# Cross-attention: longer bursts of scores and values on TensorE, group outputs in two PSUM banks, last round summed on VectorE

## The edit

The order of TensorE's work within a round changes from eight bursts of two score units and two value units to six: scores in bursts of 3, 3, 2, 3, 3, 2 units, with values in bursts of 2, 2, 2, 4, 4, 2 units behind them. Each score unit now waits for the exponential that frees its own banks, and values wait for the exponential of their pair. The outputs of successive groups go to two banks in turn, and the denominators of a group are computed into the bank of its own output, once this has been copied out. In the last round of the last group VectorE adds all 16 units, and no DMA follows.

```diff
--- before.py
+++ after.py
@@ -580,8 +580,8 @@
         last_total = m.sb("last_total", [P, J, T])
         bv = m.sb("bv", [P, G])
         s_ps = [m.ps(f"sps{i}", [P, 2, T]) for i in range(3)]
-        o_ps = m.ps("ops", [P, T])
-        d_ps = m.ps("dps", [P, T])
+
+        o_ps = [m.ps(f"ops{i}", [P, T]) for i in range(2)]
         q_loaded = [m.sem(f"q_loaded{i}") for i in range(2)]
         k_loaded = [[m.sem(f"k_loaded{i}{h}") for h in range(2)] for i in range(2)]
         v_loaded = [m.sem(f"v_loaded{i}") for i in range(2)]
@@ -597,6 +597,8 @@
         SUM_CREDIT = BY_DMA
 
         FINISH = 10
+
+        BURSTS = ((3, 2), (3, 2), (2, 2), (3, 4), (3, 4), (2, 2))
         SUMS = BY_DMA
 
         def place(u):
@@ -686,6 +688,9 @@
                 for n in range(BG):
                     for i in range(ROUNDS):
                         at = n * ROUNDS + i
+                        if at == BG * ROUNDS - 1:
+
+                            break
                         pool.wait_ge(exp_done, (at + 1) * (2 * UNITS))
                         if i:
                             pool.wait_ge(gathered, at * 16)
@@ -694,7 +699,7 @@
                         pool.dma_start(last_total[:, :, :].rearrange("p j t -> p (j t)"),
                                        pr[:, NP - 2:NP, :, :].rearrange("p u e t -> p (u e t)"),
                                        accum_op=ALU.add if i else ALU.bypass).then_inc(gathered, 16)
-                pool.wait_ge(gathered, BG * ROUNDS * 16)
+                pool.wait_ge(gathered, (BG * ROUNDS - 1) * 16)
 
             @block.tensor
             def _(pe):
@@ -724,19 +729,19 @@
                     for e in range(2):
                         j = pair * 2 + e
                         rows = slice(j * HD, (j + 1) * HD)
-                        last = pe.matmul(o_ps[rows, :], v[:, s, t, rows], pr[:, place(u), e, :],
+                        last = pe.matmul(o_ps[r][rows, :], v[:, s, t, rows], pr[:, place(u), e, :],
                                          start=opens, stop=False, skip_group_check=True)
                     last.then_inc(pv_done, 1)
 
                 def finish_sums(n, r):
 
-                    pe.wait_ge(summed, (n + 1) * (ROUNDS * SUMS) + SUM_CREDIT)
-                    pe.wait_ge(gathered, (n + 1) * (ROUNDS * 16))
-                    if not is_group(n, 0):
-                        pe.wait_ge(den_inverted, n * QUARTERS)
+                    last = int(is_group(n, BG - 1))
+                    pe.wait_ge(summed, (n + 1) * (ROUNDS * SUMS) + last * (2 * UNITS - BY_DMA) + SUM_CREDIT)
+                    pe.wait_ge(gathered, ((n + 1) * ROUNDS - last) * 16)
+                    pe.wait_ge(o_copied, n + 1)
                     for opens, part in ((True, total[:, r, :, :]), (False, last_total)):
                         for j in range(J):
-                            mm = pe.matmul(d_ps[j * HD:(j + 1) * HD, :], ones[:, 0:HD], part[:, j, :],
+                            mm = pe.matmul(o_ps[r][j * HD:(j + 1) * HD, :], ones[:, 0:HD], part[:, j, :],
                                            start=opens, stop=False, skip_group_check=True)
                     mm.then_inc(den_done, 1)
 
@@ -749,16 +754,22 @@
                         elif following is not None:
                             scores(u - 2 * UNITS, following[0], loads + 1, following[1])
 
-                    for u in range(0, 2 * UNITS, 2):
-
-                        pe.wait_ge(exp_done, n * NU + i * (2 * UNITS) + (u + 2))
-                        next_scores(u + 3)
-                        next_scores(u + 4)
-                        if first and u == 0:
-                            if not is_group(n, 0):
-                                pe.wait_ge(o_copied, n)
-                        values(u, r, loads, first and u == 0)
-                        values(u + 1, r, loads, first and u == 0)
+                    def exponentials(count):
+                        pe.wait_ge(exp_done, n * NU + i * (2 * UNITS) + count)
+
+                    ahead, u = 3, 0
+                    for made, taken in BURSTS:
+                        for v in range(ahead, ahead + made):
+                            exponentials(1 + max(k for k in range(v) if SLOTS[k % (2 * UNITS)] == SLOTS[v % (2 * UNITS)]))
+                            next_scores(v)
+                        ahead += made
+                        if first and u == 0 and n >= 2:
+                            pe.wait_ge(den_inverted, (n - 1) * QUARTERS)
+                        for v in range(u, u + taken):
+                            if v % 2 == 0:
+                                exponentials(v + 2)
+                            values(v, r, loads, first and v < 2)
+                        u += taken
                         if first and not is_group(n, 0) and u == FINISH:
                             finish_sums(n - 1, 1 - r)
 
@@ -780,7 +791,7 @@
             def _(act):
                 def take_outputs(n):
                     act.wait_ge(pv_done, (n + 1) * NU + PV_CREDIT)
-                    act.activation(ot[:, n, :], o_ps[:, :], ACT.Copy).then_inc(o_copied, 1)
+                    act.activation(ot[:, n, :], o_ps[n % 2][:, :], ACT.Copy).then_inc(o_copied, 1)
 
                 for n in range(BG):
                     for i in range(ROUNDS):
@@ -809,7 +820,7 @@
                         part = slice(i * (T // QUARTERS), (i + 1) * (T // QUARTERS))
                         if i == 0:
                             dve.wait_ge(den_done, n + 1)
-                        dve.reciprocal(inv[:, part], d_ps[:, part]).then_inc(den_inverted, 1)
+                        dve.reciprocal(inv[:, part], o_ps[r][:, part]).then_inc(den_inverted, 1)
                     if i == QUARTERS and tile == 6:
                         dve.wait_ge(o_copied, n + 1)
                         dve.wait_ge(den_inverted, (n + 1) * QUARTERS)
@@ -824,7 +835,7 @@
                     to = total[:, n % 2, :, :]
                     for i in range(ROUNDS):
                         at = n * ROUNDS + i
-                        for u in range(BY_DMA):
+                        for u in range(2 * UNITS if at == BG * ROUNDS - 1 else BY_DMA):
 
                             part = to[:, u % PAIRS * 2:u % PAIRS * 2 + 2, :]
                             dve.wait_ge(exp_done, at * (2 * UNITS) + (u + 1))
```

## The program it belongs to

```python
B, T, D, DC, NKV, NH, HD = 2, 512, 512, 384, 8192, 16, 32
def cross_attention(x, context, Wq, bq, Wk, bk, Wv, bv, Wo, bo):
    q = (x @ Wq.T + bq).reshape(B, T, NH, HD)
    k = (context @ Wk.T + bk).reshape(B, NKV, NH, HD)
    v = (context @ Wv.T + bv).reshape(B, NKV, NH, HD)
    attn = softmax(einsum('bihd,bjhd->bhij', q, k) / sqrt(HD), axis=-1)
    out = einsum('bhij,bjhd->bihd', attn, v).reshape(B, T, D)
    return out @ Wo.T + bo

x = x + cross_attention(layernorm(x), ctx_768, ...)
x = x + gated_self_attention(layernorm(x), ...)
x = x + quantised_feed_forward(layernorm(x), ...)
```

## Baseline

| | us |
|---|---|
| median of 3 runs | 2586.35 |
| lowest, highest | 2585.82, 2586.7 |
| the profiled execution: its own time | 2587.63 |
| the profiled execution: span in the trace | 2585.7 |
| PE (TensorE matmul) busy | 2372.3 (92%) |
| DVE (VectorE) busy | 2267.8 (88%) |
| ACT (ScalarE) busy | 1998.3 (77%) |
| POOL (GpSimd) busy | 304.3 (12%) |
| mean granted TensorE clock | 0.959 |

### One profiled run, no edit

How to read it: one execution, slowest core, us unless ns; L and a number is a source line. 1 busy time by engine, 2 the same in 40 slices (tenths; PEclk the granted TensorE clock), 3 DMA queues, 4 the chain that set the end, 5 groups by cost and what they waited for, 6 DMA issues and landing times. The chain is left out here.

```text
span 2585.7 us, 38436 instructions
## 1 busy us (share of the span) xinstructions
PE 2372.3 (92%) x12100; PEld 1168.9 (45%) x12103; DVE 2267.8 (88%) x2233; ACT 1998.3 (77%) x2205; POOL 304.3 (12%) x318
## 2 busy tenths in 40 slices
PE   6999999979999994999999999999999997939696
PEld 3655555545555551333333333333333334723272
DVE  3799999999999997999999999999999996780487
ACT  3788888868888884898989898989899882348274
POOL 1122212222222201200000000000000002001000
PEclk9999999989999995999999999999999998969897
DMA  4334334333334324788878887888878774557000
GB/s 187 122 136 156 122 134 155 137 120 125 134 137 155 122 98 122 185 186 195 182 194 187 192 185 192 189 197 180 190 190 186 177 155 128 195 170 176 1 1 33
DMA packets 222990, 389.46 MB, mean 151 GB/s; under 512 B 22945, under 2 KB 121505, under 8 KB 213665
## 3 DMA queue, kind: packets, MB, share of 16 engines
q1 hardware_dynamic: 213680, 321.26, 41.3%
q0 software_dynamic: 9216, 67.11, 14.0%
HBM read 205.71 MB, written 115.47 MB: 124 GB/s over the span
## 5 line engine op out<-in xcount | busy, mean ns | idle before, releaser
L795 ACT ACTIVATE a_pr<-a_sps 128x1024 f32<-128x1024 f32 x1024 | 992.7, 1022 | 132.6 <-PE a_sps L714 131.1
L835 DVE TENSOR_TENSOR a_total<-a_pr,a_total 128x1024 f32<-128x1024 f32 x880 | 1015.4, 1227 | 35.7 <-ACT a_pr L795 34.9
L383 ACT ACTIVATE c_copied<-c_sps 128x1024 bf16<-128x1024 f32 x640 | 634.7, 1024 | 161.2 <-PE c_sps L442 147.3
L714 PE MATMUL a_sps<-a_qs,a_ks 98*128 98x512 f32 x2048 | 615.0, 422 | 15.6 <-DMA a_ks<-keys_low 11.3
L714 PEld LDWEIGHTS a_sps<-a_qs,a_ks 98*128 98x128 f32 x2048 | 345.9, 188 | 489.3 <-ACT a_pr L795 428.3
L727 PE MATMUL a_ops<-a_pr,a_v 128*32 128x512 f32 x4096 | 546.5, 606 | 0.1
L480 DVE TENSOR_REDUCE c_direct<-c_sps 128x2 f32<-128x1024 f32 x384 | 459.5, 1216 | 22.6 <-PE c_sps L442 21.2
L489 DVE TENSOR_TENSOR c_top<-c_copied,c_top 128x2048 bf16<-128x2048 bf16 x300 | 364.0, 1214 | 0.7 <-ACT c_copied L383 0.7
L416 PE MATMUL c_pps<-context_parts,context_wk 128*128 128x512 f32 x1152 | 335.2, 418 | 20.6 <-DVE c_kl L474 14.0
L422 PE MATMUL c_pps<-context_wv,context_parts 128*128 128x512 f32 x1152 | 336.0, 418 | 0.0
L442 PE MATMUL c_sps<-c_kh,context_qh 32*128 32x512 f32 x2048 | 292.4, 503 | 28.3 <-DVE c_direct L480 24.9
(11 more groups left out here) (195 smaller groups left out, 1342.0 us busy)
## 6 DMA issues: line engine op xcount, KB each, us to landing
a_ks<-keys_high SPq DMA_DIRECT2D x512, 128.0 KB, 3.3
a_last_total<-a_pr POOLq DMA_DIRECT2D x64, 1024.0 KB, 8.1
keys_high<-c_kh SPq DMA_DIRECT2D x32, 1024.0 KB, 4.4
keys_low<-c_kl SPq DMA_DIRECT2D x32, 1024.0 KB, 6.7
values<-c_vs SPq DMA_DIRECT2D x32, 1024.0 KB, 8.0
a_ks<-keys_low SPq DMA_DIRECT2D x256, 128.0 KB, 3.5
a_v<-values SPq DMA_DIRECT2D x128, 256.0 KB, 4.9
context_cx<-in_context SPq DMA_DIRECT2D x32, 768.0 KB, 4.2
```

What stands on the lines that cost most here:

```text
L383: act.activation(copied[:, a // 2 % 2, a % 2, :], s_ps[SLOTS[s * NS + n]][:, :, :].rearrange("p e k -> p (e k)"), ACT.Copy).then_inc(s_cop ...
L714: last = pe.matmul(s_ps[SLOTS[u]][:, e, :], ks[:, s, j, t * P:(t + 1) * P], qs[:, r, j, :], start=True, stop=True)
L795: act.activation(pr[:, place(u), :, :], s_ps[SLOTS[u]][:, :, :], ACT.Exp).then_inc(exp_done, 1)
L835: dve.tensor_tensor(part, pr[:, place(u), :, :], part, ALU.add).then_inc(summed, 1)
```

## Measured

Faster: a run takes 1.3% less time than it did.

The changed kernel takes 2553.05 us (2552.12 to 2556.63) against 2586.52 us before; the ratio is 0.987, with a 95% interval of 0.9857 to 0.9884. The spans of the two profiled executions are 2550.3 and 2585.7 us.

What follows compares the result with a forecast made beforehand. The prediction took TensorE to bound the attention stage. From 2586.35 us it took 31 us for the 64 rounds and 5.6 us for the end, giving 2550 us, range 2541 to 2564 us.

Steps and rivals of the forecast that it cites:

- What sets the pace: Attention stage: TensorE is the limit, busy 199.55 of 200 us at granted clock 1.00; VectorE is busy 192.36 of 200 us.
- 0.32 us for a pair of turns: TensorE in a round: going from scores to values and back costs 0.32 us; six pairs instead of eight save 0.64 us.
- The one wait in a round: Third score of a round's second burst: TensorE waits about 0.15 us for an exponential, making the round 16.47 us.
- 31 us from 64 rounds: Attention rounds: each of 64 gets about 0.49 us shorter, from 16.96 to 16.47 us, 31 us in all.
- The second output bank: Each group of the attention stage: a second bank removes a wait of a few tenths of a microsecond.
- The end: Last round: sixteen VectorE additions at 1.14 us take 18.3 us, against 24.1 us until the sums start; about 5.6 us less.
- The slower case: Bursts of three scores expose the exponentials' latency: round 17.4 us, 23 us more, 2609 us; chance 0.04 of over 0.2% slower.

## Review

### Why the prediction was right

- **What sets the pace.** The forecast took TensorE as the limit of the attention stage although VectorE was almost as busy. This was right for all rounds but the first two: with 1.9 us of VectorE's work a round taken away the ordinary round (one with no turn from one group to the next in it) stayed at 16.47 us, and with half an exponential taken away it fell only by the one wait that the exponential caused. In the second round ScalarE did wait 0.71 us for VectorE, and with the shorter additions the first two rounds took 2.1 us less.
- **The cause of the gain, and the main cause of the result: fewer turns between scores and values on TensorE.** The forecast read 0.32 us for a pair of turns as what was left of the 2.12 us for two units, after 0.86 us for the values and 0.94 us for the scores. With eight, seven and six bursts a round took 16.96, 16.81 and 16.47 us; with the wait of 0.17 us set aside that is 0.32 and 0.34 us for each pair of turns. With only the bursts put back to eight of two score units and two value units, the kernel took 2577.62 us, against 2553.05 us changed and 2586.52 us before: 24.6 of the 33.5 us are theirs.
- **What a turn is.** Column-tiled value matmuls (128x32 weights) and whole-array score matmuls do not overlap at their border, 0.19 us on the way to the values and 0.13 us on the way back. Within a kind the next weights load under the running matmuls: six score matmuls start 0.235 us apart with loads of 0.19 us each. It is not the semaphore: in the changed kernel the exponential that the fifth burst of scores needs (the ninth of the run of eleven that began at 1502.14 us, 0.93 us apart) ended at about 1510.6 us, 1.7 us before that burst's first weight load at 1512.27 us, which began only when the values were through. With value matmuls over all 128 columns the round took 34.88 us, all of which the matmuls' own pace accounts for. The Trainium skill, in "TensorE: Matmul & The Clock Gate", section "Step-by-step: what each phase is for", says that TensorE can pull a weight load ahead of matmuls in flight when their row groups do not conflict or when it goes to the background buffer. The trace agrees within one kind of matmul, at the 0.235 us just given, and not at the border of the two kinds, where no load ran ahead. That the kinds of tile make the border is shown by the one run with values over all columns; what happens inside the array there no run shows.
- **The one wait in a round.** The forecast followed scores and exponentials through a round and found 0.15 us at the third score of the second burst, and 16.47 us in all. The trace has it there, as 1.82 against 1.65 us for six matmuls, and 16.47 us for the round; with a shorter exponential ahead of it the round took 16.30 us.
- **31 us from 64 rounds was a little too much.** The forecast took 0.49 us off each of 64 rounds, as if all were ordinary. The 54 ordinary intervals from round to round gave 0.485 us each, 26.2 us. The 7 that hold the turn from one group to the next gave 0.24 us each: ScalarE's copy of the old output (0.60 us) now delays the exponential that the third unit of the first burst needs, which starts 0.78 us late. The first two rounds gave 0.8 us, with a wait of 1.44 us for keys in them, but the stage was entered 0.9 us later. With the last round about 28 us came instead of 31.
- **The second output bank: this step was wrong.** It was forecast to take away a wait of a few tenths of a microsecond per group (the sum of the forecast had no term for it). The trace before shows no such wait: with one bank the new group's values started 1.13 us after the scores ahead of them, as elsewhere in the round. The wait at that place, 0.45 us, was TensorE's before the next burst of scores, for the exponentials of a whole pair of units behind ScalarE's copy. Waiting for each unit took it away: with the bursts put back to two the turn between groups took 18.78 us instead of 19.23 us. Behind the bursts of three, the copy delays an exponential that is needed earlier, and the turn took 18.99 us. No run had the single bank alone, or moved the copy.
- **The end: 5.6 us forecast, 6.5 us in the traces.** From VectorE's first addition of the last round to the sums it was 24.1 us, and the forecast set 18.3 us for sixteen additions instead (the difference is 5.8 us; the sum used 5.6). The wait for the accumulating transfer is gone as forecast: the sums start 3.27 us after the last exponential instead of 8.08 us, 4.8 us less. The forecast left out that TensorE, idle for 7 us before, did the last sums at a granted clock of 0.50, and now does them at 1.00, which is 1.7 us more. With the last round's sums put back to the transfer the kernel took 2558.65 us, 5.6 us more, and the clock was 0.50 again.
- The slower case, in which the waits between scores expose the exponentials and a round takes 17.4 us, did not come: only 0.17 us of wait appeared in an ordinary round.

The forecast took off 36.6 us; between the two profiled executions it was 35.4 us: about 28 us in the rounds, 6.5 us at the end and 0.6 us in the later stages. The medians differ by 33.5 us, because the profiled execution before was 1.1 us above its median and the one after 0.9 us below. So of the 3 us between 2550 and 2553.05 us, 1.2 us lie in these steps and about 2 us are scatter of the executions.

### What to carry to other kernels

Where an engine is fully busy, compare the starts of its bursts with the pace inside them: what is left over is the price of alternating, and it is paid per turn, so it falls with fewer, longer bursts of each kind. The number of buffers limits how long a burst of producers can be (three score slots, so three), but the consumers behind it can be gathered more freely. A longer burst of producers also leaves less room for odd work of the engine that feeds it, as a copy of 0.60 us at a turn showed. Where a slow transfer stands in the tail, an engine that has just gone idle may do the same addition sooner, and the matmuls behind it may keep their clock.

### What was not expected of the hardware

- The turn between column-tiled and whole-array matmuls costs 0.32 us a pair of turns, and nothing that could be measured when both are whole-array, in spite of a change from fp32 to fp32r.
- A gap of 7 us on TensorE before the last sums left it at a granted clock of 0.50 for the sixteen matmuls that followed (3.63 us); with a gap of 2.06 us the clock stayed at 1.00 and they took about 2.0 us. The length of the gap alone does not tell: in the changed kernel's first round a gap of 1.44 us was followed by a granted clock of 0.50 within a microsecond (1042.36 to 1043.40 us).
